# Recurrence of a diagonal LSTM: the input parts of two steps in one product

## The chip, the cores and the metric

The kernel runs on all 8 cores of one Trainium2 chip, each core on its own eighth of the batch, with nothing exchanged between them. The metric is the device time of the slowest core in microseconds. Before the change it is 689.55 us, the median of 3 runs (688.67 to 690.82).

## The reference

The input is an image batch x of 64 x 64 channels x 32 x 32. Three layers follow one another, each added to its input: a diagonal LSTM over the image (group normalisation ahead of it), a bidirectional state-space layer over the 1024 pixels as tokens, and a mixture of experts. The change touches the first layer alone:

```
feat  = itos_w @ skew(gn(x)) + itos_b            # row r is moved right by r columns
for n in range(63):                              # one diagonal per step
    gates = stos_w[:,:,0] @ shift_down(h) + stos_w[:,:,1] @ h + stos_b + feat[n]
    i, g, f, o = split(gates)
    c_new = sigmoid(f) * c + sigmoid(i) * tanh(g)
    h_new = c * sigmoid(o)                       # the old c
```

So a step works on all 32 image rows at once (64 channels, 8 images a core), and pixel (r, w) belongs to step n = r + w. Steps 0 to 31 get more and more rows with a pixel; from step 32 on the first rows are finished and drop out.

## The kernel before, in words

A core has 8 images. The 64 channels of images 0 to 3 lie on partitions 0 to 63 and those of images 4 to 7 on partitions 64 to 127, so every product is made for two halves, `h` = 0 and 1, each with a 64 x 64 weight tile. Columns are (image row, image): 4 columns per row, up to 128. `XN` holds the normalised image as (pixel, image), pixels in rows of 32; the pixels of one diagonal lie 31 pixels apart in it.

For each of the 63 steps (`DIAGS`), TensorE makes four gates (o, i, f, g), in this order of pairs: (o, i), then (f, g) (`GATE_ORDER`). The function `tiles` issues one product for both halves (the matmul call is line 427, so all of this bears the label L427). A gate is the sum of four products in a PSUM bank: the bias (`WB`, times a row of ones in bf16), the x part (`WT` part 0, times a diagonal of `XN`, f32), and two products with h of the step before (`WT` parts 1 and 2, f32). The bank is `GATE_AT`'s: 0 to 3 for the four gates of even steps and 4 to 7 for those of odd ones. A product in f32 shows as two matmul records. Step n's bias and x parts are issued before the wait for `h_ready`, behind step n-1's h products. They wait until the bank's last reader of step n-2 is done: `ig_done` for the pair (o, i), `c_ready` for the pair (f, g).

ScalarE follows with four activations (o at L805, i at L807, f at L809, g at L811), GpSimd with f times c (L1374) and the residual of the diagonal (L1379), VectorE with h = c * o (L1082), i * g in two halves (L1088, into spare columns of the bank of f) and the sum that is the new c (L1092). From step 36 on VectorE also does one piece of set-up work for the next layer after each step, 22 pieces in all. No planner orders this stage: each engine runs its loop over the steps, and semaphores tie them together. All of the next layer's TensorE work waits for the last step. Ahead of the loop, ScalarE (L798) and VectorE (L1034) write two images each of `XN`, and GpSimd fills constants.

## Time and profile before

| what | value |
|---|---|
| median of 3 runs | 689.55 us |
| the profiled execution's own time | 686.8 us |
| its span on the slowest core (core 3) | 685.0 us |
| spans of the 8 cores | 675.4 to 685.0 us |
| TensorE busy over the span | 543.7 us, 79%, 8516 matmuls |
| matmuls of L427 (f32) | 3024, mean 256 ns |
| matmuls of L427 (bf16, bias) | 504, mean 218 ns |
| VectorE, ScalarE, GpSimd busy | 443.2, 321.3, 211.1 us |

All numbers come from one profiled execution on its slowest core; times are microseconds from its first instruction. A matmul's busy time contains its way through the array, and several run at once, so sums of durations say less than the times at which instructions start. PE is TensorE's matmuls, PEld its weight loads, DVE VectorE, ACT ScalarE, POOL GpSimd. The recurrence lies between 39 and 143 us.

### The profile page before, as it was taken

Reading aid. Unit: us, or ns where it says so; the run is one execution under the profiler, and the core shown is the slowest. Engines: PE = TensorE matmul, PEld = TensorE weight load, DVE = VectorE, ACT = ScalarE, POOL = GpSimd, SP = SyncE. Lnnn points to the kernel's source line nnn. Section 1 sums busy time; section 2 is a strip of 40 time slices with the busy share of each in tenths; the row PEclk is TensorE's granted clock in tenths of the full one; section 3 lists DMA queues with packets and bytes.
Section 4 is the critical chain, followed back from the end, with each engine's and each line's share of the span. In section 5 each row is a group of like instructions: output and inputs, shape, how many; then the busy total and the mean of one; then the engine's idle time right before and its main releaser. Section 6 shows DMA issues by size and latency. Waiting matters only on the chain.

```text
span 685.0 us, 19839 instructions; the slowest of 8 cores (675.4 to 685.0 us)
## 1 busy us (share of the span) xinstructions
PE 543.7 (79%) x8516; PEld 341.7 (50%) x8516; DVE 443.2 (65%) x958; ACT 321.3 (47%) x698; POOL 211.1 (31%) x317
## 2 busy tenths in 40 slices
PE   0079997746988899979888998999789879897257
PEld 0068886632455673435466533646653353674142
DVE  0757776542726784868768666876876687684544
ACT  0055553346473367763335685614569560444100
POOL 0124554300444341152324307214340711453100
PEclk9999999756985799989979999898999999799659
DMA  8200001010500100520110023200000420100021
GB/s 221 88 4 4 5 5 48 31 56 0 122 1 1 33 3 2 111 53 21 32 33 3 2 47 77 63 19 16 2 3 15 109 62 0 33 3 3 0 61 32
DMA packets 10024, 24.40 MB, mean 36 GB/s; under 512 B 2360, under 2 KB 5584, under 8 KB 8912
## 3 DMA queue, kind: packets, MB, share of 16 engines
q1 hardware_dynamic: 8400, 21.57, 12.9%
q10 hardware_dynamic: 1536, 1.55, 0.9%
q8 instruction: 67, 1.10, 0.7%
q14 instruction: 21, 0.17, 0.1%
HBM read 6.87 MB, written 3.67 MB: 15 GB/s over the span
## 4 chain that ended last, share of the span: by engine, by line
PE 58%; DVE 21%; ACT 10%; issue 5%; POOL 2%; ACTq 2%; DMA 1%; POOLq 0%; DVEq 0%
PE ps L427 12%; PE ps L514 7%; PE ps L694 6%; DVE sb_work L1316 5%; PE ps L706 4%; PE ps L617 4%; PE ps L536 4%; PE ps L509 3%; PE ps L601 3%; PE ps L715 2%; PE ps L681 2%; PE ps L459 2%; DVE sb_work L1106 2%; DVE sb_work L1194 2%; DVE sb_work L1100 1%
## 5 line engine op out<-in xcount | busy, mean ns | idle before, releaser
L984 ACT ACTIVATE sb_work<-ps 128x512 f32<-128x512 f32 x128 | 67.2, 600 | 73.7 <-PE ps L706 63.4
L427 PE MATMUL ps<-sb_work 64*64 64x36 f32 (+31 forms) x3024 | 89.8, 256 | 11.0 <-issue 10.3
L1316 DVE TENSOR_TENSOR sb_work<-sb_work,ps 128x512 f32<-128x512 f32 x128 | 80.1, 682 | 19.6 <-PE ps L694 18.4
L427 PEld LDWEIGHTS ps<-sb_work 64*64 64x64 f32 x3024 | 78.6, 146 | 16.6 <-issue 11.3
L1443 POOL TENSOR_TENSOR sb_work<-sb_work 128x256 f32<-128x256 f32 x64 | 45.8, 726 | 111.0 <-DVE sb_work L1334 110.9
L1392 POOL TENSOR_TENSOR sb_work<-sb_work,sb_hdelta 128x512 bf16<-128x512 f32 x32 | 37.3, 1201 | 111.6 <-DVE sb_work L1161 111.6
L694 PE MATMUL ps<-sb_work 32*128 32x128 f32 x256 | 52.6, 332 | 17.3 <-DVE sb_work L1316 15.5
L1427 POOL TENSOR_TENSOR sb_work<-sb_work 128x256 f32<-128x256 f32 x64 | 45.5, 733 | 46.4 <-DVE sb_work L1194 46.4
L514 PE MATMUL ps<-sb_work,sb_wc 128*128 128x512 f32 x128 | 57.3, 597 | 0.0
L694 PEld LDWEIGHTS ps<-sb_work 32*128 32x128 f32 x256 | 38.9, 215 | 31.2 <-DVE sb_work L1316 19.1
L1264 DVE TENSOR_TENSOR sb_work<-sb_work,ps 128x512 f32<-128x512 f32 x64 | 41.1, 684 | 19.4 <-PE ps L601 19.4
L1334 DVE SCALAR_TENSOR_TENSOR sb_work<-sb_work,sb_cols,ps 128x256 f32<-128x256 f32 x64 | 30.5, 477 | 28.5 <-PE ps L715 24.9
L1374 POOL TENSOR_TENSOR sb_work<-sb_work 128x128 f32<-128x128 f32 (+30 forms) x62 | 24.6, 397 | 75.1 <-ACT sb_work L811 46.6
L706 PE MATMUL ps<-sb_work 128*32 128x128 f32 x1024 | 43.2, 321 | 4.4 <-DVE sb_work L1334 4.4
L1088 DVE TENSOR_TENSOR ps<-ps,sb_work 64x128 f32<-64x128 f32 (+30 forms) x124 | 33.4, 269 | 18.8 <-ACT sb_work L811 14.9
L459 PE MATMUL ps<-sb_ident,sb_work 128*128 128x128 f32 x128 | 25.6, 349 | 24.1 <-DVE sb_work L1125 20.4
L858 ACT ACTIVATE sb_work<-ps,sb_cols 128x512 f32<-128x512 f32 x48 | 31.5, 685 | 19.0 <-PE ps L514 16.7
L514 PEld LDWEIGHTS ps<-sb_work,sb_wc 128*128 128x128 f32 x128 | 23.4, 189 | 31.6 <-issue 30.9
L706 PEld LDWEIGHTS ps<-sb_work 128*32 128x32 f32 x1024 | 32.1, 128 | 13.1 <-issue 6.4
L805 ACT ACTIVATE ps<-ps 128x128 f32<-128x128 f32 (+31 forms) x63 | 14.8, 236 | 48.5 <-PE ps L427 48.5
L427 PE MATMUL ps<-sb_ones_bf,sb_work 64*64 64x128 bf16 (+31 forms) x504 | 30.7, 218 | 8.1 <-ACT sb_work L798 6.3
L919 ACT ACTIVATE sb_work<-ps 128x512 f32<-128x512 f32 x8 | 4.8, 598 | 68.4 <-PE ps L617 68.4
(173 smaller groups left out, 1078.1 us busy)
## 6 DMA issues: line engine op xcount, KB each, us to landing
sb_work<-sb_work SPq DMA_DIRECT2D x48, 256.0 KB, 4.7
out<-sb_work SPq DMA_DIRECT2D x8, 256.0 KB, 3.2
sb_work<-t_scratch SPq DMA_DIRECT2D x3, 512.0 KB, 3.6
sb_work<-in_x SPq DMA_DIRECT2D x4, 256.0 KB, 7.5
sb_work<-in_x ACTq DMA_DIRECT2D x4, 256.0 KB, 6.6
t_scratch<-sb_work SPq DMA_DIRECT2D x1, 768.0 KB, 5.8
sb_reset<-in_reset SPq DMA_DIRECT2D x1, 512.0 KB, 7.4
sb_work<-in_share_of SPq DMA_DIRECT2D x1, 512.0 KB, 6.9
```

The source lines that it names most:

```text
L427: ins = mm(to, w, rhs[rows], start=start, stop=stop, skip_group_check=True, tile_position=(C * h, C * (h ^ GATE_AT[g][3])))
L459: t = nc.tensor.transpose(dst[:, Q * (k % KH):Q * (k % KH + 1)], src[:, Q * k:Q * k + Q], ident[:])
L514: ins = mm(o, wc[:, e, jj, 0:DI], xs[:, a:a + HALF], start=jj == 0, stop=jj == 1)
L694: ins = mm(ps[:, 4, Q * q:Q * q + Q], BCS[p0:p0 + 32, b, Q * c:Q * c + Q], C4[p0:p0 + 32, q, Q * c:Q * c + Q], start=True, stop=True, tile ...
L706: ins = mm(ps[hs, bank, ys], XDT[:, q, c, hs], LMS[k % 2][:, q, h, :], start=q % 2 == 0, stop=k == 0, skip_group_check=True, tile_position ...
L984: do(LMS[k % 2][:, q, :, :], ps[:, q, :].rearrange("p (h t) -> p h t", h=HEADS), ACT.Exp, bias=0.0).then_inc(exp_done.sem, 1)
L1088: tt(ig[mine], gate(GATE_I, n, h, N), GG[par][other, 0:N], ALU.mult).then_inc(ig_done, 1)
L1264: tt(XW[i % NST], XD[:, b, HALF * u:HALF * u + HALF], ps[:, 4 + i % 2, :], ALU.mult).then_inc(scaled.sem, 1)
L1316: tt(LM[:, q, :, :], LM[:, q, :, :], ps[:, 4, Q * q:Q * q + Q].unsqueeze(1).to_broadcast([P, HEADS, Q]), ALU.mult).then_inc(m_done.sem, 1)
L1392: tt(V[:, k, :, :], W2[:, Q * k:Q * k + Q].unsqueeze(1).to_broadcast([P, HEADS, Q]), hdelta[:].unsqueeze(2).to_broadcast([P, HEADS, Q]), A ...
L1427: tt(hv(XDEC[:, k % 2, 2 * e:2 * e + 2, :]), hv(XDT[:, 2 * e:2 * e + 2, c, :]), ZT[:, c, 2 * e:2 * e + 2, HEADS:2 * HEADS].unsqueeze(3).to ...
L1443: tt(SZ[:, qs, cs], SZ[:, qs, cs], XC[:, qs, cs], ALU.mult).then_inc(yg_done.sem, 1)
```

## The change

The x parts and biases are made for two steps of the same parity, n and n+2, in one product of up to 256 columns. Each gate and parity still has one bank, but now with two slots of 128 columns side by side, one for n and one for n+2. Step n issues the inputs of only one pair of gates: (o, i) where n//2 is even, (f, g) where it is odd; the first two steps issue both. The number of columns stays about the same; the number of input matmuls and weight loads is halved. For the one access pattern to serve both diagonals, the rows of `XN` become 34 pixels wide with two zeros in front, and zeros stand behind the last row. The product i * g moves to columns 256 and up of the bank of f. The waits keep their semaphores and numbers.

```diff
@@ -146,6 +146,8 @@
             return cols[a:b, n:n + 1]
 
         WORK = 47900
+        XN_ROW = WD + 2
+        XN_T = (XN_ROW - 1) * (HT + 1) + DIAGS + 1 + 3
         work = sb("work", [P, WORK])
         ps = ctx.enter_context(nc.psum_tensor("ps", [P, 8, HALF], F32))
         top = [0]
@@ -161,7 +163,10 @@
         WT = carve(3 * NGATE * C).rearrange("p (s m) -> p s m", s=3)
         pairavg = carve(P)
         state0 = carve(2 * (HT + 1)).rearrange("p (v r) -> p v r", v=2)
-        XN = carve(G4 * T).rearrange("p (t b) -> p t b", b=G4)
+
+        XNS = carve(XN_T * G4)
+        XN = XNS.rearrange("p (t b) -> p t b", b=G4)
+        XN_ROWS = XNS[:, 0:HT * XN_ROW * G4].rearrange("p (r w b) -> p r w b", r=HT, b=G4)
 
         Hs = [carve((HT + 1) * G4) for _ in range(2)]
         Cs = [carve(COLS) for _ in range(2)]
@@ -327,17 +332,25 @@
 
 
         GATE_COL = {GATE_O: 0, GATE_F: C, GATE_I: 2 * C, GATE_G: 3 * C}
-        GATE_AT = {GATE_O: (0, 4, 0, 0), GATE_F: (1, 4, 0, 0), GATE_I: (2, 4, 0, 1), GATE_G: (3, 4, 0, 1)}
+
+
+        GATE_AT = {GATE_O: (0, 0, 0), GATE_F: (1, 1, 0), GATE_I: (2, 0, 1), GATE_G: (3, 1, 1)}
+        IG_AT = 2 * COLS
         GATE_ORDER = ((GATE_O, GATE_I), (GATE_F, GATE_G))
         XN_ACT = 2
-        INITS = 5
+        INITS = 7
         SETUP_FROM = 36
 
         def gate(g, n, h, N):
 
-            bank, step, col0, swap = GATE_AT[g]
-            at = C * (h ^ swap)
-            return ps[at:at + C, bank + step * (n % 2), col0:col0 + N]
+            at = C * (h ^ GATE_AT[g][2])
+            return whole_gate(g, n, N)[at:at + C]
+
+        def whole_gate(g, n, N):
+
+            bank, phase, _ = GATE_AT[g]
+            col0 = COLS * ((n // 2 + phase) % 2)
+            return ps[:, 4 * (n % 2) + bank, col0:col0 + N]
 
         def span(n):
 
@@ -418,36 +431,51 @@
             pe.wait_ge(gb_step, 8)
             pe.wait_ge(xn_ready, G4)
 
-            def tiles(n, s, g, rhs, N, start, stop):
+            def tiles(w, g, to, rhs, start, stop):
 
                 for h in range(2):
                     rows, m = slice(C * h, C * h + C), slice(GATE_COL[g], GATE_COL[g] + C)
-                    to = gate(g, n, h, N)
-                    w = WB[rows, m] if s is None else WT[rows, s, m]
-                    ins = mm(to, w, rhs[rows], start=start, stop=stop, skip_group_check=True,
-                             tile_position=(C * h, C * (h ^ GATE_AT[g][3])))
+                    ins = mm(to(h), w[rows, m], rhs[rows], start=start, stop=stop, skip_group_check=True,
+                             tile_position=(C * h, C * (h ^ GATE_AT[g][2])))
                 return ins
+
+            def inputs(n, two):
+
+
+                if n >= 2:
+
+                    pe.wait_ge(*((ig_done, 2 * (n - 1)) if two == GATE_ORDER[0] else (c_ready, n - 1)))
+                (r0, r1), steps = span(n), 1 if n + 2 >= DIAGS or (n < 2 and two == GATE_ORDER[1]) else 2
+                index = lambda m: (XN_ROW - 1) * span(m)[0] + m + 2
+                rows = max(min(HT, m + 1) - span(m)[0] for m in (n, n + 2)[:steps])
+                step = (index(n + 2) - index(n)) * G4 if steps == 2 else G4
+                at = XN[:, index(n), :]
+                x = bass.AP(at.tensor, at.offset, [at.ap[0], [step, steps], [(XN_ROW - 1) * G4, rows], [1, G4]])
+
+                def to(g, N):
+                    bank, phase, swap = GATE_AT[g]
+                    c0 = COLS * ((n // 2 + phase) % 2)
+                    return lambda h: ps[C * (h ^ swap):C * (h ^ swap) + C, 4 * (n % 2) + bank, c0:c0 + steps * COLS].rearrange(
+                        "p (s m) -> p s m", m=COLS)[:, :, 0:N]
+
+                N = G4 * max(r1 - r0, rows)
+                for g in two:
+                    tiles(WB, g, to(g, N), ones_bf[:, 0:N].unsqueeze(1).to_broadcast([P, steps, N]), True, False)
+                for g in two:
+                    tiles(WT[:, 0, :], g, to(g, G4 * rows), x, False, False)
 
             for n in range(DIAGS):
                 r0, r1 = span(n)
                 N, H = G4 * (r1 - r0), Hs[n % 2]
-                inside = min(HT, n + 1) - r0
-                a = (WD - 1) * r0 + n
-                for two in GATE_ORDER:
-                    if n >= 2:
-
-                        pe.wait_ge(*((ig_done, 2 * (n - 1)) if two == GATE_ORDER[0] else (c_ready, n - 1)))
-                    for g in two:
-                        tiles(n, None, g, ones_bf[:, 0:N], N, True, False)
-                    for g in two:
-                        tiles(n, 0, g, XN[:, a:a + (WD - 1) * (inside - 1) + 1:WD - 1, :], G4 * inside, False, False)
+                for two in GATE_ORDER if n < 2 else GATE_ORDER[n // 2 % 2:][:1]:
+                    inputs(n, two)
                 if n:
                     pe.wait_ge(h_ready, n)
                 for two in GATE_ORDER:
                     for g in two:
-                        tiles(n, 1, g, H[:, G4 * (r0 + 1):G4 * (r1 + 1)], N, False, False)
+                        tiles(WT[:, 1, :], g, lambda h: gate(g, n, h, N), H[:, G4 * (r0 + 1):G4 * (r1 + 1)], False, False)
                     for g in two:
-                        tiles(n, 2, g, H[:, G4 * r0:G4 * r1], N, False, True).then_inc(gate_mm, 1)
+                        tiles(WT[:, 2, :], g, lambda h: gate(g, n, h, N), H[:, G4 * r0:G4 * r1], False, True).then_inc(gate_mm, 1)
             pe.wait_ge(c_ready, DIAGS - 1)
             pe.wait_ge(gate_done, 4 * DIAGS)
             pe.wait_ge(w_loaded, W_ALL)
@@ -795,20 +823,21 @@
             act.preload_act_table_set(GATESET)
             act.wait_ge(gn_ready, 1)
             for b in range(XN_ACT):
-                do(XN[:, :, b], X[:, b, :], ACT.Identity, scale=RSTD[:, b:b + 1], bias=SHIFT[:, b:b + 1]).then_inc(xn_ready, 1)
+                do(XN_ROWS[:, :, 2:XN_ROW, b], X[:, b, :].rearrange("p (r w) -> p r w", r=HT), ACT.Identity, scale=RSTD[:, b:b + 1], bias=SHIFT[:, b:b + 1]).then_inc(xn_ready, 1)
             for n in range(DIAGS):
                 r0, r1 = span(n)
                 N, par = G4 * (r1 - r0), n % 2
+                to = lambda g: whole_gate(g, n, N)
                 act.wait_ge(gate_mm, 4 * n + 1)
                 if n >= 2:
                     act.wait_ge(c_ready, n - 1)
-                do(ps[:, 4 * par, 0:N], ps[:, 4 * par, 0:N], ACT.Sigmoid, bias=0.0).then_inc(gate_done, 1)
+                do(to(GATE_O), to(GATE_O), ACT.Sigmoid, bias=0.0).then_inc(gate_done, 1)
                 act.wait_ge(gate_mm, 4 * n + 2)
-                do(ps[:, 4 * par + 2, 0:N], ps[:, 4 * par + 2, 0:N], ACT.Sigmoid, bias=0.0).then_inc(gate_done, 1)
+                do(to(GATE_I), to(GATE_I), ACT.Sigmoid, bias=0.0).then_inc(gate_done, 1)
                 act.wait_ge(gate_mm, 4 * n + 3)
-                do(SF[par][:, 0:N], ps[:, 4 * par + 1, 0:N], ACT.Sigmoid, bias=0.0).then_inc(gate_done, 1)
+                do(SF[par][:, 0:N], to(GATE_F), ACT.Sigmoid, bias=0.0).then_inc(gate_done, 1)
                 act.wait_ge(gate_mm, 4 * n + 4)
-                do(GG[par][:, 0:N], ps[:, 4 * par + 3, 0:N], ACT.Tanh, bias=0.0).then_inc(gate_done, 1)
+                do(GG[par][:, 0:N], to(GATE_G), ACT.Tanh, bias=0.0).then_inc(gate_done, 1)
             act.wait_ge(h_ready, DIAGS)
             act.wait_ge(setup_step, SETUP)
             def norm_square(t, n):
@@ -1031,7 +1060,7 @@
             stt(SHIFT, ps[:, 4, 0:G4], -1.0, RSTD, ALU.mult, ALU.mult).then_inc(gn_ready, 1)
             dve.wait_ge(gn_ready, 1)
             for b in range(XN_ACT, G4):
-                ts(XN[:, :, b], X[:, b, :], RSTD[:, b:b + 1], SHIFT[:, b:b + 1], ALU.mult, ALU.add).then_inc(xn_ready, 1)
+                ts(XN_ROWS[:, :, 2:XN_ROW, b], X[:, b, :].rearrange("p (r w) -> p r w", r=HT), RSTD[:, b:b + 1], SHIFT[:, b:b + 1], ALU.mult, ALU.add).then_inc(xn_ready, 1)
 
 
             def setup_weights():
@@ -1071,7 +1100,7 @@
                 r0, r1 = span(n)
                 N, par = G4 * (r1 - r0), n % 2
                 c, c_new = Cs[par][:, G4 * r0:G4 * r1], Cs[1 - par][:, G4 * r0:G4 * r1]
-                so, ig = ps[:, 4 * par, 0:N], ps[:, 4 * par + 1, COLS:COLS + N]
+                so, ig = whole_gate(GATE_O, n, N), ps[:, 4 * par + 1, IG_AT:IG_AT + N]
 
                 if n:
                     dve.wait_ge(c_ready, n)
@@ -1354,6 +1383,8 @@
             nc.gpsimd.memset(ones_bf[:], 1.0).then_inc(init_done, 1)
             for H in Hs:
                 nc.gpsimd.memset(H[:, 0:G4], 0.0).then_inc(init_done, 1)
+            nc.gpsimd.memset(XN_ROWS[:, :, 0:2, :], 0.0).then_inc(init_done, 1)
+            nc.gpsimd.memset(XNS[:, HT * XN_ROW * G4:XN_T * G4], 0.0).then_inc(init_done, 1)
             pool.wait_ge(rec_loaded, REC_ALL)
             spread = lambda v: state0[:, v, 0:HT].unsqueeze(2).to_broadcast([P, HT, G4])
             rows_of = lambda a: a.rearrange("p (r b) -> p r b", b=G4)
```

## Rows read from the trace of the kernel before

**Rows 1.** Windows by stage: window, length, busy per engine (instructions), granted clock, DMA share, GB/s.

```profile
47.30:60.74 13.44, 13.37 (x512) 11.86 (x504) 10.63 (x37) 7.90 (x37) 6.19 (x18) 1.00 0.02 5
60.74:90.87 30.13, 28.83 (x1069) 26.15 (x1065) 22.47 (x77) 16.67 (x77) 15.82 (x38) 1.00 0.02 5
90.87:102.50 11.63, 10.30 (x406) 9.04 (x399) 8.33 (x30) 5.72 (x30) 6.16 (x14) 1.00 0.02 5
102.50:142.64 40.14, 30.06 (x1333) 26.75 (x1324) 23.79 (x117) 14.14 (x96) 14.36 (x48) 0.84 0.12 39
```

**Rows 2.** Chain of waits, 60 to 143 us: start, length, what.

```profile
92.91 0.39 issue
...
118.92 1.56 issue
```

**Rows 3.** Windows between such pieces, L427 alone: length, PE (x), PEld (x), clock, DMA.

```profile
97.30:101.02 3.72, 3.33 (x128) 2.90 (x128) 1.00 0.02 4
...
104.75:108.75 4.00, 3.05 (x128) 2.60 (x128) 1.00 0.03 6
...
104.75:105.90 1.15, 1.15 (x57) 1.13 (x56) 1.00 0.02 7
...
135.68:139.68 4.00, 3.39 (x129) 3.29 (x129) 0.50 0.19 53
```

**Rows 4.** DMA queues, 60.29 to 139.68 and 105.95 to 106.05 us: packets, MB, share.

```profile
q8 instruction: 21, 0.34, 2.0%
...
q8 instruction: 1, 0.02, 84.6%
```

**Rows 5.** Timeline, VectorE and TensorE, steps 19 to 21: start, length, instruction.

```profile
71.53 0.29 DVE L1082 TENSOR_TENSOR sb_work<-sb_work,ps 128x128 f32<-128x128 f32 x1
...
72.83 0.29 DVE L1092 TENSOR_TENSOR sb_work<-ps,sb_work 128x128 f32<-128x128 f32 x1
73.15 0.29 DVE L1082 TENSOR_TENSOR sb_work<-sb_work,ps 128x128 f32<-128x128 f32 x1
...
73.17 0.25 PE L427 MATMUL ps<-sb_ones_bf,sb_work 64*64 64x128 bf16 x4
...
74.55 0.29 DVE L1082 TENSOR_TENSOR sb_work<-sb_work,ps 128x128 f32<-128x128 f32 x1
```

**Rows 6.** Timeline, VectorE, steps 52 and 53.

```profile
125.77 0.20 DVE L1082 TENSOR_TENSOR sb_work<-sb_work,ps 128x44 f32<-128x44 f32 x1
...
126.77 0.20 DVE L1082 TENSOR_TENSOR sb_work<-sb_work,ps 128x40 f32<-128x40 f32 x1
...
127.66 0.30 DVE L1060 TENSOR_TENSOR sb_work<-sb_work,sb_bpart 128x144 f32<-128x144 f32 x1
```

**Rows 7.** Timeline, TensorE, input pairs at 128 and at 40 columns.

```profile
88.78 0.25 PE L427 MATMUL ps<-sb_ones_bf,sb_work 64*64 64x128 bf16 x4
...
89.07 0.43 PE L427 MATMUL ps<-sb_ones_bf,sb_work 64*64 64x128 bf16 x4
...
125.45 0.21 PE L427 MATMUL ps<-sb_ones_bf,sb_work 64*64 64x40 bf16 x4
...
125.69 0.21 PE L427 MATMUL ps<-sb_ones_bf,sb_work 64*64 64x40 bf16 x4
```

**Rows 8.** Timeline, TensorE, the clock at 0.50: the starts of two steps.

```profile
132.55 0.22 PE L427 MATMUL ps<-sb_ones_bf,sb_work 64*64 64x24 bf16 x4
...
133.94 0.22 PE L427 MATMUL ps<-sb_ones_bf,sb_work 64*64 64x20 bf16 x4
```

**Rows 9.** Timeline, TensorE, step 1: bias and x part.

```profile
41.32 0.35 PE L427 MATMUL ps<-sb_ones_bf,sb_work 64*64 64x128 bf16 x4
41.43 0.36 PE L427 MATMUL ps<-sb_work 64*64 64x8 f32 x8
```

**Rows 10.** Timeline, GpSimd and ScalarE ahead of the loop.

```profile
19.82 0.30 POOL L1360 COPY sb_work<-sb_work 128x128 f32<-128x128 f32 x1 [18.35 <-DMA sb_work<-in_pairavg]
...
34.78 4.13 ACT L798 ACTIVATE sb_work<-sb_work 128x1024 f32<-128x1024 f32 x2
```

## The prediction

> **What bounds the kernel now.** I read five views. The windows of the recurrence first [rows 1]: from the end of step 3's h to the end of step 62's it takes 47.30 to 142.64, 95.3 us of the span of 685.0, and nothing else of weight runs beside it. By stage a step costs 13.44/9 = 1.49 us (steps 4 to 12), 30.13/19 = 1.59 (13 to 31), 11.63/7 = 1.66 (32 to 38) and 40.14/24 = 1.67 (39 to 62). That is odd: from step 32 on a step has fewer columns each time (124 down to 4), and its products, activations and multiplies all get shorter, but the step does not.
>
> The chain of waits says why [rows 2]: between stretches of TensorE products stand pieces called "issue", time in which TensorE waits for nothing that the profile shows, 0.39 to 1.56 us each. The windows cut at the ends of these pieces [rows 3] hold 128 matmuls and 128 weight loads each (up to two more where one lies across an edge), 256 TensorE instructions, whatever the step does; from 97.30 to 139.68 there are eleven, the first and the last of which are shown, 42.38/11 = 3.85 us each. The last has the clock at 0.50 and at most 16 columns where the first has 100 and more, and takes 4.00 against 3.72. The DMA view of 60.29 to 139.68 has 21 packets on the queue of kind "instruction", 0.34 MB, so 16 KB each [rows 4]: one for each 256 instructions. So from about 60 us on TensorE runs out of instructions once per block and waits for the next. 256 instructions are 256/112 = 2.29 steps (3528 matmuls and as many loads over 63 steps are 56 and 56 a step), and 3.85/2.29 = 1.68: the time of a late step is that of its instructions' delivery.
>
> What a step would take without it is seen where no pause falls. At 128 columns the h multiply starts at 71.53 and, two steps on, at 74.55: 3.02 us, 1.51 a step [rows 5]. The loop there is TensorE, ScalarE's tanh, VectorE's two products, sum and h: the sum ends at 72.83 + 0.29 = 73.12 and h follows at 73.15. With 40 to 44 columns one step without a pause is 125.77 to 126.77, 1.00 [rows 6].
>
> The Trainium skill ("Runtime: NRT & Kernel Launch", Instruction fetch mechanics) says that instructions come in 16 KiB blocks of 256, with which the rows agree, and that crossing a block is mostly hidden, since dispatch is slower than the refill. By that half of the rule the change would give next to nothing; the trace disagrees, with pauses of 0.39 to 1.56 us [rows 2], and I go by the trace. It is a rival below.
>
> **The change part by part.**
> Instructions. A step had 8 bias matmuls and 16 for the x part (8 products of two passes each), with a load each: 48 instructions, beside 64 for the two h products. After it has one pair of gates for two steps: 4 + 8 matmuls with loads, 24 instructions. So 88 a step in place of 112. Over the recurrence 3024 input instructions become about 65*24 = 1560 (the first two steps issue both pairs): 1464 fewer, 5.7 blocks.
>
> Columns. They stay: a product of 256 columns replaces two of 128. In the rising half the x products cover two rows (8 columns) more than needed, by the rate below 0.02 us: nothing. The rate: in step 31 a gate pair's bias and x part at 128 columns lie between 88.78 and 89.07, 0.29 us, with runs of 4 elements in the source, and at 40 columns between 125.45 and 125.69, 0.24 [rows 7]. So 128 columns more cost up to 0.29, and a doubled pair takes about 0.55; two at 40 columns (0.48) become one at 80, about 0.26. Bounds for what the trace doesn't show, a three-level access pattern of 256 columns: 0.40 (if it also saves issue time) to 0.85 us (if reading runs of four were to halve the rate of the x part). I take 0.55, since the source is already read in such runs at no loss.
>
> Late steps (39 to 62). Before, 24*112/256 = 10.5 blocks, 40.14 us. After, 24*88/256 = 8.25 blocks at 3.85 us: 31.8, a gain of 8.4. What is late next: the step itself. VectorE also does one piece of set-up after each step from 36 to 57, such as 0.30 us behind the sum and ahead of the next h [rows 6]; the pauses hide part of it today. The delivery would allow 3.85/2.91 = 1.32 a step, a step of the loop needs 1.0 and up to 0.3 of set-up, so the two are near each other and some pauses will fall on the loop's late legs. I give back 1.0 us: 7.4 gained. Bounds: blocks at 4.01 and 2 us back, 5.0; blocks that no longer bind at all, a step at 1.2, 11.3. With the clock at 0.50 (from 130 us) a step is 1.39 us of pure TensorE work, 132.55 to 133.94 [rows 8]; of its 112 instructions 24 are gone after, and with them 24/112 of the time or 0.3: 1.1, under 1.32. The clock's fall costs the new kernel no more than the old.
>
> Middle (32 to 38). Delivery at 1.32 no longer binds; the step shrinks from 1.51 to 1.32 over these seven, mean 1.44 with a little for the wait below: 10.1 in place of 11.63, a gain of 1.5 (0.7 to 2.0).
>
> Full width (13 to 31). A block now lasts 2.91*1.51 = 4.4 us, over 3.85, so no pause is left. In its place comes a wait. The wide product of gates f and g (in steps 4k+2 and 4k+3) waits for the sum of the step before last, as it did, but it is now up to 0.55 us long and nothing of the other pair stands before it. Queued behind it are this step's h products; who waits for those is ScalarE's sigmoid and then h. From the end of the sum (73.12) it is 0.05 us to the start of those inputs (73.17), and h ends at 73.44, so with the same 0.05 the h products could start at 73.49: 0.32 us are free [rows 5]. At step 20 (184 columns, between 0.29 at 128 and 0.55 at 256) the wide pair takes 0.41, late by 0.1; at 31 it is late by 0.2. Of four steps in a row two pay in full, and these share one loop: 0.03 to 0.05 a step on average, so 1.49 to 1.51 becomes 1.53. 19*1.53 = 29.1 against 30.13: a gain of 1.0 (from -0.5, if each late product is paid once per step, to 1.8).
>
> Steps 4 to 12: the x part is narrow, the free 0.32 us hold it, there are no pauses: 0. In the first steps TensorE is full; two of them issue a bias of 256 columns where 128 would do for now. The narrow one takes 41.32 to 41.43, 0.11 us [rows 9], so 0.2 us are lost.
>
> Rest. The 34-wide input rows have the same element counts for the two normalisations on ScalarE (34.78, 4.13 us, [rows 10]) that release TensorE at 39.05; the two new memsets (256 and 272 elements) go on GpSimd ahead of 19.82, up to which it has waited 18.35 us for a DMA [rows 10]: 0. Without that cover they would cost no more than two copies of 128 columns, 0.6. ScalarE and VectorE read the same columns from other addresses, 0. The wait numbers are the same; no DMA of the kernel moves, all just start earlier. Behind the recurrence the same instructions follow in the same order; only where blocks end shifts: 0, +-1.
>
> Sum: 0.2 - 1.0 - 1.5 - 7.4 = -9.7 us. The profiled execution is 686.8 us (span 685.0 and 1.8 around it), so 677.1; the median of the runs shown is 689.55, 2.75 above that. Every core runs the same recurrence, so the slowest moves as the others: 689.55 - 9.7 = 679.85, said as 679.8.
>
> **Rivals.**
> (1) The pauses shrink less. For: a pause ends some time after its packet, and a block that is asked for only when a part of the last one is used up would come later when the steps per block grow. Of the block from 104.75 to 108.75 the packet starts near 106.0 [rows 4]: 113 instructions go in the first 1.15 us [rows 3], and the pause ends 2.75 us behind the packet's start. If this first part grew with 112/88 to 1.5, a block would take 4.2, the late steps 34.6 + 1.0, a gain of 4.5, and the sum is about -7; with the full-width steps and the set-up at their dear ends it is down to -2.1: 682.5 to 687.4. Against: blocks took 3.73 to 4.0 with long steps, short steps and the half clock alike.
> (2) The pauses go entirely, since the lead gathered in the slow steps lasts to the end: late steps at 1.2 us and cheaper: -13 to -15, 675 to 677. Against: they stand at steps of 1.0 us.
> (3) Delivery is hidden and the pauses belong to something else that comes every 3.7 to 4 us: then only the half-clock steps gain, 6*0.2, less 1.0 for the wait and 0.2 at the start: 0 +- 2, 689.5. Against: 128 and 128 in every window. This is what the rule of the Trainium skill named above would leave.
> (4) Slower: the pauses stay, per step, and TensorE has lost its slack. Place: the f and g products behind the sum, steps 13 to 45. Price: 0.1 to 0.2 us late in two of four steps with nothing to absorb it, 33*0.075 = 2.5, and if the access pattern reads at half rate 0.32 more in each, 4 to 6: 692 to 695. It decides from the point where the wide pair takes over 0.32 us and the blocks' pauses don't fall under today's. For: that wait is on the loop by [rows 5]. Against: the pauses go with the instruction count.
>
> **How the numbers follow.** My forecast (-13 to -7.5) 0.63, (1) 0.19, (2) 0.05, (3) 0.06, (4) 0.07. A measurement here tells a change from none at about 0.3%, 2.1 us. Faster 0.87, same 0.06, slower 0.07. The range 675 to 685.5 holds the forecast and most of (1) and (2), a little over 8 in 10; its ends are the sum with all terms cheap (0.2 - 1.8 - 2.0 - 11.3 = -14.9) and with the dear ones near -4.5.
>
> **What would show it.** The windows of the recurrence: 7784 matmuls in all in place of 8516; its length from the end of step 3's h 85 to 87 us in place of 95.3; in the chain of waits the "issue" pieces start at about step 36 rather than 15 and are some 8, not 15; between them still 128 and 128, in 3.7 to 4.0 us; 21 to 23 instruction packets by the recurrence's end where 27 stood. In steps 13 to 31, TensorE's h products starting 0.1 to 0.2 us behind h in two of four steps. Wrong would be: pauses as long and as many per step as before; blocks of well over 4.1 us; bias and x parts of 256 columns over 0.6 us; or a recurrence shorter by nine with the rest longer by as much.

## The result, and the profile after

The changed kernel takes 680.0 us (median of 4 runs, 679.75 to 681.25), the kernel before 690.2 beside it (4 runs, 688.7 to 691.7). The ratio is 0.9854, 95% interval 0.9828 to 0.988: faster by 1.5%, 10.2 us against the 9.7 forecast. In some executions the cores of a die are granted a lower clock and the time is longer; a ratio here is that of the fast executions alone, a median that of all. This result is from one chip. On two others the ratio was 0.998 and 0.995, with 1 inside the interval, although the recurrence was shorter there too; the last experiment is about that.

The profiled execution is 679.75 us with a span of 677.9. Its slowest core is 6 (core 3 in the profile before). The two profiled executions are only 7.05 us apart, since the one of the kernel before, 686.8, lay 3.4 under its median.

Windows of the recurrence on core 6, cut as in [rows 1] (steps 4 to 12, 13 to 31, 32 to 38, 39 to 62), with the same columns:

```profile
45.60:59.19 13.59, 12.60 (x396) 10.40 (x396) 10.64 (x36) 8.05 (x38) 6.21 (x18) 1.00 0.02 6
59.19:88.01 28.82, 28.52 (x836) 22.61 (x836) 22.47 (x77) 16.58 (x77) 15.89 (x38) 1.00 0.02 4
88.01:98.10 10.09, 10.00 (x316) 7.52 (x308) 8.25 (x30) 5.77 (x30) 6.20 (x14) 1.00 0.02 4
98.10:127.91 29.81, 26.53 (x1052) 21.72 (x1044) 23.41 (x116) 13.83 (x95) 14.19 (x48) 0.87 0.16 52
```

Read the second column: 13.59, 28.82, 10.09 and 29.81 us where [rows 1] have 13.44, 30.13, 11.63 and 40.14. 95.3 us have become 82.3. VectorE (fifth column), ScalarE and GpSimd are as busy as before in each stage; only TensorE has fewer instructions, and the step no longer stands still while its work shrinks.

The windows between the pauses, line 438 alone (line 427 before), which answer [rows 3]:

```profile
112.39:116.12 3.73, 3.00 (x128) 2.32 (x128) 1.00 0.04 10
116.12:119.57 3.45, 2.65 (x128) 2.21 (x128) 1.00 0.06 19
119.57:123.30 3.73, 3.56 (x128) 3.27 (x128) 0.59 0.32 104
123.30:127.31 4.01, 3.56 (x130) 3.48 (x129) 0.50 0.20 53
```

There are still 128 matmuls and 128 weight loads between one pause and the next, in 3.45 to 4.01 us. But these four windows are all: the first pause now ends at 112.39, in step 50, where [rows 2] had them from 92.91 on and, more seldom, before. Steps 39 to 49 take the same 13.39 us on each of the eight cores, 1.22 a step, without a pause.

Idle time of TensorE in the recurrence by what ended it: us, times, the longest. After:

```profile
PE ps L438 <- issue: 1.3, 5, 0.4
PEld ps L438 <- issue: 1.9, 5, 0.5
PEld ps L438 <- DVE sb_work L1111: 10.3, 34, 0.6
```

and before:

```profile
PE ps L427 <- issue: 11.7, 15, 1.6
PEld ps L427 <- issue: 19.3, 16, 6.3
```

Fifteen pauses with 11.7 us have become five with 1.3. (Over the eight cores, 11 to 16 pauses with 7.6 to 11.7 us have become 2 to 5 with 0.6 to 2.3.) What TensorE waits for now is the h product of VectorE (line 1111), which is the loop itself. The DMA queue that carried 27 packets of kind "instruction" from 39 us to the end of the recurrence carries 21, first before and then after:

```profile
q8 instruction: 27, 0.44, 1.9%
...
q8 instruction: 21, 0.34, 1.6%
```

The chain of waits after shows the loop unbroken at full width, and a late pause:

```profile
64.51 0.30 DVE sb_work L1121
64.84 0.30 DVE sb_work L1111
65.18 0.68 PE ps L438 x16
65.88 0.26 ACT ps L834
...
115.78 0.34 issue
```

Sum, h, the h products, sigmoid: each starts 0.02 to 0.04 us behind the one before it.

### The profile page after: what moved, and what is told of

Same layout as the page of the kernel before. It is cut to its first block, busy times and chain, and to the rows that moved or that the text cites. A ratio compares the mean times of both kernels' runs of the same rounds, so it can differ in the third digit from the quotient of the medians.

```text
span 677.9 us, 18377 instructions; the slowest of 8 cores (664.7 to 677.9 us)
## 1 busy us (share of the span) xinstructions
PE 544.6 (80%) x7784; PEld 333.4 (49%) x7784; DVE 442.0 (65%) x958; ACT 320.5 (47%) x698; POOL 211.6 (31%) x319
## 3 DMA queue, kind: packets, MB, share of 16 engines
q10 hardware_dynamic: 1536, 1.55, 0.9%
HBM read 6.87 MB, written 3.67 MB: 16 GB/s over the span
## 4 chain that ended last, share of the span: by engine, by line
PE 56%; DVE 22%; ACT 11%; issue 4%; POOL 2%; ACTq 2%; DMA 1%; POOLq 0%; DVEq 0%
PE ps L438 8%; PE ps L542 7%; PE ps L722 6%; PE ps L734 5%; PE ps L645 4%; PE ps L564 4%; DVE sb_work L1345 4%; PE ps L743 3%; PE ps L629 3%; PE ps L537 3%; PE ps L709 2%; PE ps L487 2%; DVE sb_work L1135 2%; DVE sb_work L1223 2%; DVE sb_work L1129 1%
## 5 line engine op out<-in xcount | busy, mean ns | idle before, releaser
L438 PE MATMUL ps<-sb_work 64*64 64x128 f32 (+31 forms) x2536 | 82.7, 268 | 3.3 <-issue 1.3
L438 PEld LDWEIGHTS ps<-sb_work 64*64 64x64 f32 x2536 | 67.3, 143 | 13.9 <-DVE sb_work L1111 10.3
L722 PE MATMUL ps<-sb_work 32*128 32x128 f32 x256 | 54.2, 339 | 16.0 <-DVE sb_work L1345 14.2
L722 PEld LDWEIGHTS ps<-sb_work 32*128 32x128 f32 x256 | 40.2, 221 | 30.6 <-DVE sb_work L1345 18.2
L1363 DVE SCALAR_TENSOR_TENSOR sb_work<-sb_work,sb_cols,ps 128x256 f32<-128x256 f32 x64 | 30.5, 477 | 34.7 <-PE ps L743 30.3
L734 PE MATMUL ps<-sb_work 128*32 128x128 f32 x1024 | 45.6, 333 | 2.9 <-DVE sb_work L1363 2.9
L1117 DVE TENSOR_TENSOR ps<-ps,sb_work 64x128 f32<-64x128 f32 (+30 forms) x124 | 33.4, 269 | 13.4 <-ACT sb_work L840 9.1
L734 PEld LDWEIGHTS ps<-sb_work 128*32 128x32 f32 x1024 | 33.5, 132 | 12.1 <-issue 6.8
L542 PEld LDWEIGHTS ps<-sb_work,sb_wc 128*128 128x128 f32 x128 | 23.4, 189 | 31.6 <-issue 30.9
L743 PE MATMUL ps<-sb_work 32*32 32x128 f32 x896 | 36.0, 307 | 0.0
L1437 POOL TENSOR_TENSOR sb_work<-sb_work 128x1024 f32<-128x1024 f32 x8 | 18.7, 2366 | 51.2 <-DVE sb_work L1219 51.2
```

The source lines that it names most:

```text
L438: ins = mm(to(h), w[rows, m], rhs[rows], start=start, stop=stop, skip_group_check=True, tile_position=(C * h, C * (h ^ GATE_AT[g][2])))
L542: ins = mm(o, wc[:, e, jj, 0:DI], xs[:, a:a + HALF], start=jj == 0, stop=jj == 1)
L722: ins = mm(ps[:, 4, Q * q:Q * q + Q], BCS[p0:p0 + 32, b, Q * c:Q * c + Q], C4[p0:p0 + 32, q, Q * c:Q * c + Q], start=True, stop=True, tile ...
L734: ins = mm(ps[hs, bank, ys], XDT[:, q, c, hs], LMS[k % 2][:, q, h, :], start=q % 2 == 0, stop=k == 0, skip_group_check=True, tile_position ...
L743: ins = mm(ps[hs, bank, ys], ST[hs, q, :], ED[hs, q, Q * c:Q * c + Q], start=False, stop=True, skip_group_check=True, tile_position=(32 * ...
```

## The experiments

My theory: TensorE is held by the supply of its instructions, some 3.6 to 3.9 us per 256, and the change helps by issuing fewer of them. Rivals: what helps is the wide product itself (W), or the new placement in PSUM and in the padded rows (P). Stage times are the mean of the 8 cores of one profiled execution, worked out from the ends of the h multiplies in the trace. The experiments ran on other chips than the first comparison, so their times in all are set beside runs on the same chip:

| kernel | instructions a step | us per step, 13 to 31 | 32 to 38 | us, steps 39 to 62 | us, step 3 to 62 (cores) |
|---|---|---|---|---|---|
| before | 112 | 1.60 | 1.58 | 38.9 | 93.9 (91.8 to 95.3) |
| layout kept, products split | 112 | 1.64 | 1.57 | 38.5 | 94.9 (92.0 to 96.9) |
| wide, 24 tiny products added | 112 | 1.64 | 1.51 | 40.5 | 96.2 (93.7 to 98.5) |
| wide biases, split x | 104 | 1.53 | 1.44 | 36.7 | 89.3 (87.8 to 91.5) |
| split biases, wide x | 96 | 1.52 | 1.44 | 32.8 | 85.3 (84.5 to 86.6) |
| after | 88 | 1.52 | 1.44 | 29.7 | 82.2 (81.3 to 82.6) |
| set-up moved | 88 | 1.52 | 1.50 | 30.5 | 83.5 (82.3 to 84.5) |
| no x part of f and g | 80 | 1.49 | 1.41 | 29.5 | 81.2 (80.8 to 81.8) |
| no biases | 80 | 1.50 | 1.48 | 29.5 | 81.9 (81.2 to 82.5) |
| biases in the activations | 80 | 1.64 | 1.55 | 31.6 | 88.1 (87.7 to 88.9) |

**Layout kept, products split again: 112 instructions a step.**

```diff
-for g in two:
-    tiles(WB, g, to(g, N), <ones, steps x N>, True, False)
-for g in two:
-    tiles(WT[:, 0, :], g, to(g, G4 * rows), x, False, False)
+for k in range(steps):
+    for g in two:
+        tiles(WB, g, slot(g, k, N), ones_bf[:, 0:N], k == 0, False)
+for k in range(steps):
+    for g in two:
+        tiles(WT[:, 0, :], g, slot(g, k, G4 * rows), xk, False, False)
```

> The changed kernel with its layout, its slots, its waits and its place for the inputs of steps n and n+2, but every bias and x product is made for one step alone again: 112 TensorE instructions a step as before, in place of 88. Theory S (TensorE is supplied with 256 instructions per some 3.8 us, and the count alone matters): the recurrence from step 3's h to step 62's is back at 93 to 95 us (82.3 in the changed kernel), late steps at 1.6 us, pauses called issue of 0.4 to 1.5 us from about 60 us on, time 688 to 691. Rival P (the gain comes from where the inputs are issued and what they wait for): stays near 82 to 85 us and 680 to 683.

Measured: as before in each stage of the table, within 1.0 us over the recurrence; 704.1 us (4 runs) beside 702.4 of the kernel before (7 runs) on that chip. (My 688 to 691 for the time in all took the first chip's level for granted.) Windows of its slowest core, steps 13 to 31 and 39 to 62:

```profile
61.62:92.84 31.22, 29.58 (x1072) 26.08 (x1065) 22.42 (x77) 17.05 (x78) 15.84 (x38) 1.00 0.02 5
...
103.61:142.46 38.85, 29.95 (x1311) 26.77 (x1300) 23.62 (x117) 14.12 (x94) 13.98 (x48) 0.81 0.12 40
```

and pieces of its chain of waits:

```profile
119.12 1.31 issue
120.42 3.17 PE ps L438 x128
...
126.65 0.95 issue
...
130.13 1.47 issue
```

It has the banks, the rows of 34 and the places of the changed kernel, and the times and pauses of the old one. P falls: placement gives nothing.

**Wide products kept, 24 instructions added: 112 a step again.**

```diff
+for k in range(3):
+    for g in two:
+        tiles(WB, g, <columns 504:508 of the gate's bank>, ones_bf[:, 0:4], False, False)
```

> The changed kernel, wide products kept, plus 12 bias-shaped matmuls of 4 columns a step (24 instructions with their loads), written to unused columns: 112 a step, while the columns hardly grow. S: as slow as split112 within 2 us, recurrence 92 to 96 us, pauses back at every 256th instruction. Rival W (the gain is that wide products take less of TensorE's own time): 12 starts of some 0.015 us are 0.2 us a step in time that is mostly free, so 82 to 86 us.

Measured: 40.5 us for the late steps, 704.8 in all in one execution. Windows of core 1, steps 13 to 31 and 39 to 62:

```profile
61.04:90.72 29.68, 29.62 (x1056) 26.06 (x1056) 22.41 (x76) 16.56 (x77) 15.85 (x38) 1.00 0.02 5
...
101.15:141.04 39.89, 31.37 (x1340) 28.40 (x1331) 23.94 (x116) 14.54 (x96) 14.13 (x48) 0.77 0.12 39
```

Products of 4 columns, which write where nobody reads, take the whole gain away: late steps are 10.8 us longer than after's, and 1.6 longer than in the kernel before. This decides against W. The count of instructions is what costs.

**Only one of the two kinds wide: 104 and 96 a step.** The first splits the x products alone, the second the bias products alone, each with its half of the first diff.

> Of the change only the biases are made for two steps at once, the x parts one by one: 104 instructions a step. S: 24 late steps are 9.75 blocks of 3.8 us, 37 us (29.7 in the changed kernel, 39 before), and the middle keeps part of its pauses: recurrence 88 to 91 us. P: 82 to 84.

> Of the change only the x parts are made for two steps at once, the biases one by one: 96 instructions a step. S: 24 late steps are 9 blocks of 3.7 to 3.8 us, 33 to 34 us, the stage of steps 13 to 31 as in the changed kernel (1.52 a step): recurrence 85 to 87 us. P, or a gain that belongs to the x products alone: 82 to 83.

Measured: 696.8 us in all with 104 instructions (one execution) and 693.95 with 96 (two). The window of steps 39 to 62 on core 0 of the first:

```profile
98.18:136.14 37.96, 31.12 (x1224) 28.32 (x1216) 23.97 (x116) 15.03 (x95) 14.13 (x48) 0.75 0.12 41
```

and on core 1 of the second:

```profile
97.56:131.71 34.15, 28.63 (x1127) 24.11 (x1120) 23.48 (x116) 14.25 (x95) 14.35 (x48) 0.79 0.14 46
```

With 112, 104, 96 and 88 instructions the late steps take 38.5 to 38.9, 36.7, 32.8 and 29.7 us: per 256 instructions 3.67 to 3.71, 3.76, 3.65 and 3.60; with the tiny products added it is 3.86. So one price of 3.6 to 3.9 us fits all. With 88 it is in part the loop's price: steps 39 to 49 have no pause (3.54 us per 256), and only 50 to 62 do (3.65). From step 13 to 38 the kernel with 104 has the times of the one with 88, since there the loop binds; I had expected pauses to be left in steps 32 to 38.

The kernel with 104 shows one thing more. In steps 39 to 47 it takes 3.38 us per 256 and in steps 48 to 55 4.39. The first is little less than the 3.45 us of the shortest block between two pauses in any trace, so TensorE ran hardly faster there than supply can follow, and little can have been fetched ahead. The second holds a block that came late. On core 6, line 438 alone, columns as in [rows 3]:

```profile
108.31:112.04 3.73, 2.65 (x129) 2.23 (x129) 1.00 0.02 4
112.04:114.93 2.89, 2.58 (x128) 2.18 (x128) 1.00 0.76 271
114.93:117.41 2.48, 0.14 (x7) 0.01 (x2) 1.00 0.03 7
```

The first row is a usual block. The next one, 112.04 to 117.41, takes 5.37 us. Its 128 matmuls and 128 loads are issued by 114.93, while the kernel's own write of finished image rows to memory (768 KB to `t_scratch`) keeps the DMA engines 76% busy; the instruction packet starts only at 114.93, 2.9 us behind the pause where 1.0 to 1.3 is usual, and TensorE stands for most of the 2.5 us that follow. On all eight cores this block takes 4.83 to 5.37 us. From there on the clock is lower too, which adds to the 4.39.

In all traces of this case together, 497 blocks lie between two pauses. 428 of them take 3.45, 3.73 or 4.00 us. Of the packets, 39 start more than 1.9 us behind the pause, and in each case the kernel's own transfers kept the DMA engines at least 30% busy until then (60% in the mean). The reverse does not hold: many packets start on time beside such transfers. No run moves a transfer, so that the transfer is what delays the packet is read from the traces and not shown by an experiment.

**No x products for gates f and g: 80 a step.**

```diff
-for g in two:
+for g in (two if two == GATE_ORDER[0] else ()):
     tiles(WT[:, 0, :], g, to(g, G4 * rows), x, False, False)
```

> The changed kernel without the x parts of the gates f and g, so another result; 80 instructions a step on average, and the inputs that wait for the sum are the biases alone (0.1 us and not 0.3 to 0.55). If the wide f and g products behind the sum delay the full-width steps as the prediction says, steps 13 to 31 fall from 1.516 us to 1.47 to 1.49; if those steps are bound by the loop through the h products alone, they stay at 1.51. Late steps fall in both cases, to 1.15 to 1.2.

Measured: 29.5 us for the late steps. The window of steps 13 to 31 on core 4:

```profile
58.24:86.47 28.23, 27.12 (x756) 20.40 (x756) 22.45 (x77) 16.56 (x77) 15.83 (x38) 1.00 0.02 4
```

At full width the wide product of f and g therefore costs 0.03 us a step (1.516 against 1.486). In the late steps I had expected 1.15 to 1.2 us a step; it is 1.23. Eight instructions fewer bring 0.2 us against the changed kernel's 29.7, or 1.4 against the 30.9 that it took on this chip, where a gain by 88 to 80 would be 2.7.

**Set-up moved from behind the sum to behind the h multiply, every second step from step 5 on.**

```diff
-SETUP_FROM = 36
+SETUP_FROM = 5
...
+if n >= SETUP_FROM and n % 2:
+    next(setup, None)
 if n < DIAGS - 1:
...
-if n >= SETUP_FROM:
-    next(setup, None)
```

> The changed kernel with VectorE's 22 pieces of set-up moved: behind the h multiply of the odd steps 5 to 47, where VectorE waits about 0.25 us for the tanh, and no longer between the sum and the next h of steps 36 to 57. If the set-up is exposed in the late steps as the prediction says, steps 39 to 62 lose 1 to 3 us (from 29.8 to 27 to 29), less what pieces over 0.25 us cost in the wide steps (up to 1): time 0 to 2.5 us under the changed kernel's. Rival: late steps are held by the supply of instructions alone, and it is equal or 1 us slower.

Measured: no stage is shorter than in the table's row for after, and the late steps are 0.4 us shorter than the 30.9 of the changed kernel on this chip. In all it is 692.35 us (7 runs, 679 to 715) beside 692.0 of the changed kernel (12 runs, 690 to 719), a scatter in which 1 or 2 us cannot be seen. The windows of steps 32 to 38 and 39 to 62 on its slowest core:

```profile
88.92:99.38 10.46, 10.19 (x316) 7.62 (x308) 9.01 (x32) 5.83 (x30) 6.43 (x14) 1.00 0.02 4
99.38:130.83 31.45, 25.36 (x1052) 20.98 (x1044) 21.66 (x101) 13.87 (x95) 14.08 (x48) 0.92 0.15 49
```

Fifteen VectorE instructions fewer in the last stage (101 against 116) do not bring the 1 to 3 us that I had expected. But the set-up was on the path. The chain of waits of the changed kernel holds this piece in step 50:

```profile
112.27 0.64 DVE sb_share_of L1082
```

Step 50 takes 1.54 us on each core of the changed kernel and 1.06 with the set-up moved. Steps 39 to 50 together fall from 14.9 to 14.4 us, but steps 51 to 62 rise from 14.8 (15.9 on this chip) to 16.1: instructions come no faster, and what one step wins the next pauses take back. So the rival was right, and a piece on VectorE costs nothing in steps where TensorE will wait for instructions anyway. In steps 32 to 38 the large piece now falls behind the h of step 31, and step 32 takes 1.91 us for 1.51.

**Biases as an operand of the four activations: no bias products, 80 a step.**

```diff
-do(to(GATE_O), to(GATE_O), ACT.Sigmoid, bias=0.0).then_inc(gate_done, 1)
+do(to(GATE_O), to(GATE_O), ACT.Sigmoid, bias=BCOL[:, 0, 0:1]).then_inc(gate_done, 1)
...
-    tiles(WB, g, to(g, N), <ones, steps x N>, True, False)
```

> The changed kernel without the bias products: ScalarE adds the biases in its four activations (a bias per partition), and the x product is the first into its bank. 80 TensorE instructions a step in place of 88, and each wide pair 0.1 us shorter. If what is left of the supply limit and of the late f and g inputs still counts: steps 13 to 31 from 1.516 to 1.49 to 1.50, steps 39 to 62 from 30 to 28.5 to 29.5, recurrence 80.5 to 82 us, time 0.5 to 2 us under the changed kernel's on the same chip. Rival: the loop through the engines holds all steps by now and ScalarE's bias operand costs something: recurrence 82 to 84, no gain.

Measured: 697.1 us (8 runs, 686 to 715) beside 690.25 of the changed kernel (12 runs). The recurrence takes 88.1 us against 82.2, outside both ranges that I had given. Windows of steps 13 to 31 and 39 to 62 and two activations of a full step, core 1:

```profile
60.54:91.60 31.06, 28.75 (x760) 20.73 (x760) 22.45 (x76) 21.86 (x78) 15.83 (x38) 1.00 0.01 4
...
102.47:134.03 31.56, 26.37 (x960) 20.64 (x952) 23.39 (x116) 21.73 (x97) 14.12 (x48) 0.90 0.15 48
...
72.55 0.34 ACT L834 ACTIVATE ps<-ps,sb_work 128x128 f32<-128x128 f32 x1 [0.45 <-PE ps L439]
...
73.32 0.38 ACT L840 ACTIVATE sb_work<-ps,sb_work 128x128 f32<-128x128 f32 x1
```

The same two in the changed kernel:

```profile
70.32 0.26 ACT L834 ACTIVATE ps<-ps 128x128 f32<-128x128 f32 x1 [0.51 <-PE ps L438]
...
70.93 0.27 ACT L840 ACTIVATE sb_work<-ps 128x128 f32<-128x128 f32 x1
```

A bias from SBUF makes the activation 0.08 and 0.11 us longer (0.26 to 0.34, 0.27 to 0.38). Such activations lie on the loop, and the step is 0.12 longer (1.64 against 1.52), although it issues eight instructions fewer. The Trainium skill ("ScalarE: Activation LUTs", What ACT_TABLE_LOAD costs) gives about 93 ns for each such pointer operand, and the rows agree.

**No biases at all: 80 a step,** the kernel above without its ScalarE price.

```diff
-    tiles(WB, g, to(g, N), <ones, steps x N>, True, False)
-for g in two:
-    tiles(WT[:, 0, :], g, to(g, G4 * rows), x, False, False)
+    tiles(WT[:, 0, :], g, to(g, G4 * rows), x, True, False)
```

> The changed kernel with the bias products left out and nothing in their place (another result): 80 TensorE instructions a step, wide pairs 0.1 us shorter, ScalarE's activations as short as before (0.26 us at 128 columns, 0.34 in actbias). If the loop h products - activations - products and sum - h is what holds the steps now, and actbias lost only by its longer activations: steps 13 to 31 at 1.49 to 1.50 (1.516 in the changed kernel, 1.636 in actbias), steps 39 to 62 at 28 to 29 us (30, 31.6), recurrence 80 to 81.5. Rival: actbias lost by the x products opening the banks, or by something else in TensorE: then it is at 84 to 88 as well.

Measured: recurrence 81.9 us, its late steps 29.5. On core 4, steps 13 to 31 and 39 to 62:

```profile
59.59:88.05 28.46, 27.88 (x760) 20.83 (x760) 22.46 (x76) 16.52 (x77) 15.85 (x38) 1.00 0.02 4
...
98.10:127.94 29.84, 24.56 (x960) 19.41 (x952) 23.39 (x116) 13.48 (x95) 14.29 (x48) 0.94 0.15 51
```

The late steps missed the 28 to 29 us I had expected, although this core issues 92 matmuls fewer than after's (960 against 1052). Two things hold them. Steps 39 to 49 take 13.4 us, as with 88 instructions: there the loop binds. And in the steps behind them the pauses have not gone; TensorE's idle time on this core by what ended it, and then the block before the longest pause with the one before it, line 438 alone:

```profile
PE ps L438 <- issue: 2.3, 3, 1.4
...
115.28:119.00 3.72, 2.89 (x128) 2.38 (x128) 1.00 0.02 4
119.00:121.14 2.14, 1.89 (x93) 1.62 (x94) 1.00 0.58 191
121.14:123.83 2.69, 1.01 (x48) 0.79 (x44) 1.00 0.11 31
```

The block from 119.00 to 123.83 takes 4.83 us. Its packet starts at 121.14, behind transfers that kept the DMA engines 58% busy, and the pause at its end is 1.4 us long. Every core with this kernel has such a block, of 4.55 to 4.83 us. So supply still costs it 1.0 to 2.4 us of pauses, by late packets, and a price per 256 cannot simply be carried on below 88. The 1.48 of steps 32 to 38 in the table is a matter of the clock: cores 4 to 7 have 1.44 as after's, cores 0 to 3, granted 0.81 there, 1.51.

Set against the kernel with biases on ScalarE, 81.9 to 88.1, the bias operand alone costs 6.2 us.

**The two kernels again, on other chips.** The same files, for the rest behind the recurrence.

> The changed kernel once more, beside runs of the kernel before on the same chip, since two of three cores of the first comparison differed more behind the recurrence than in it. Theory: ratio 0.983 to 0.988 whatever this chip's level; recurrence from step 3's h to step 62's 82 to 83 us on every core; what follows it between 535 and 560 us by the core's granted clock. Rival (the change lengthens the rest by some 2 us, by the places at which blocks of instructions end): the rest is longer than the kernel before's at the same granted clock.

> The kernel before once more, for a profile of this chip: recurrence 92 to 96 us, and a rest that spreads over the cores as the changed kernel's does (theory), or stays under 543 us on all (rival: only the changed kernel has the long ones).

> The changed kernel beside actbias on one chip: recurrence 82 to 84 us; median 9 to 11 us under the kernel before's.

Measured on a second chip: 692.0 for the changed kernel (12 runs) and 702.2 for the one before (17 runs); the ratio of the comparison is 0.998, 0.993 to 1.002. On a third: 690.25 (12) and 692.2 (17), 0.995, 0.990 to 1.001. The intervals include no change. I had expected 0.983 to 0.988 on the second and 9 to 11 us between the medians on the third, and missed both. The scatter (690.8 to 723.0 before, 689.6 to 718.6 after, on the second chip) is larger than the gain. The recurrence itself is 94.5 us before on the second chip (there is no profile of that kernel on the third), and 83.3 and 84.1 after. The 84.1 contains two cores of 87.5 us, which were granted a clock of 0.81 in it and took 1.64 us a step at full width; the other six have 82.9. What scatters is the rest, with the clock granted there. One stretch of the kernel before, core 1 of its execution on the second chip:

```profile
200.00:330.00 130.00, 120.37 (x1241) 73.80 (x1241) 84.54 (x160) 69.69 (x119) 44.09 (x47) 0.75 0.13 30
```

and core 3 of the profile first read:

```profile
200.00:330.00 130.00, 115.75 (x1268) 68.72 (x1266) 91.37 (x169) 67.81 (x114) 45.13 (x47) 0.88 0.13 30
```

Granted clock 0.75 against 0.88, 1241 matmuls against 1268 and VectorE 84.5 us busy against 91.4. Compared core by core at like mean clock (0.885 to 0.905 over the span), the changed kernel's cores are 9 us shorter on both chips (679.3 to 670.2 and 678.6 to 669.4 in the mean), and some 10 us at 0.84 to 0.87. On the third chip there are executions of both kernels in which no core fell under 0.87: 11 of the kernel before with a median of 691.0 us, and 3 of the changed one with 680.7, the 10 us of the first chip. But the changed kernel had fewer of them. On the second chip 14 of 17 executions before and 12 of 12 after had a core under 0.87, on the third 6 of 17 and 9 of 12, and one such core sets the time. By so few executions this is a tendency; whether the change causes it is not shown.

## Why the prediction came out, point by point

**The mechanism was right:** supply of instructions, one block of 256 at a time. The four counts and the padded kernel show it. The count of matmuls came out too, 7784.

**Start:** forecast +0.2, measured +0.11 (2.27 us from the first matmul to step 0's h, then 2.38). Steps 4 to 12: forecast 0, measured +0.02 in the mean of the cores.

**Steps 13 to 31:** forecast -1.0; -1.3 between the two profiled cores, -1.6 in the mean of 8. The wait of the wide f and g products was forecast at 0.03 to 0.05 a step, and without their x part it is 0.03. Timeline of steps 30 and 31, VectorE and TensorE:

```profile
86.06 0.30 PE L438 MATMUL ps<-sb_ones_bf,sb_work 64*64 64x256 bf16 x4
...
86.16 0.29 DVE L1111 TENSOR_TENSOR sb_work<-sb_work,ps 128x128 f32<-128x128 f32 x1 [0.15 <-ACT ps L834]
...
87.55 0.28 PE L438 MATMUL ps<-sb_ones_bf,sb_work 64*64 64x248 bf16 x4
```

The wide pair starts at 86.06 behind the sum, h ends at 86.45, and the h products start at 86.67 instead of 0.05 behind it: late by 0.2, as forecast for this step.

**Steps 32 to 38:** forecast -1.5; -1.5 between those cores, -1.0 in the mean.

**Steps 39 to 62: the mis-sized term.** Forecast -7.4, measured -10.3 and in the mean -9.2. I had 8.25 blocks at 3.85 us and 1.0 us back, 32.8; it is 29.7. The failing parts: 3.85 was one core's price, and the mean of the eight is 3.71, so 30.6, 1.2 less. The 1.0 us for set-up was added to the blocks, as if the two followed one another. Set-up did come to light (0.5 us in step 50), but instructions went on arriving meanwhile, and the later pauses were shorter by as much, as the run with the set-up moved shows; the two overlap. And I let blocks bind from step 36 or so, while steps 39 to 49 were held by the loop, at 1.22 us where 3.71 a block would make 1.28: 0.6 of the remaining 0.9; the steps behind them, at 1.25, are the rest. So there are 5 pauses, not some 8, the recurrence is 82.3 us, not 85 to 87, and rival (2) (no pauses at all) was half true. The step at a clock of 0.50 came out: forecast 1.1 us, and step 61 takes 1.11 on every core; before, steps 60 and 62 took 1.37.

**The rest behind the recurrence: a term I put at 0, +-1.** The recurrence is 11.8 us shorter in the mean of the cores, the median time only 10.2. From the end of step 62 to the end of the span the mean core took 538.9 before and 542.8 after, and the slowest 542.4 and 550.0. Windows of after, from 330 us to the end, on core 6:

```profile
330.00:678.00 348.00, 291.33 (x3467) 170.41 (x3458) 233.15 (x452) 157.13 (x262) 102.54 (x120) 0.86 0.12 29
```

and on core 1:

```profile
330.00:664.70 334.70, 278.68 (x3439) 162.54 (x3438) 231.37 (x446) 156.43 (x260) 101.56 (x119) 0.90 0.13 30
```

Nearly the same work takes 348 us at a clock of 0.86 and 335 at 0.90. Cores 3, 6 and 7 are the long ones, with mean clocks of 0.88 to 0.89, the others of 0.89 to 0.90. My sign of being wrong, a rest longer by as much as the recurrence is shorter, was thus partly there: between the two slowest cores the recurrence is 13.0 us shorter and the rest 7.6 longer. But the rest follows the clock and not the kernel. The kernel before had such cores in its second profiled execution (rest 543 to 561 us). A straight line through the rest of its 16 profiled cores against the clock that each was granted in it gives an estimate for a core at that clock; the cores of the changed kernel lie 1.3 us above it in the mean of one execution and 1.6 and 1.5 below it in the two others. So the change does not lengthen the rest at a given clock by more than this scatter. Whether it leads to the lower clock more often stays open, as said above. That the time came out within 0.5 us is luck: 2.1 us too little gain in the recurrence met 1.6 us lost behind it.

**The rivals.** (1), blocks coming later with fewer instructions a step: the windows are 3.45 to 4.01 us and the packets start 1.05 to 1.14 us behind the pause on core 6, where 1.0 to 1.3 was usual before, so no. Late blocks do exist, for the other reason named above. The prediction said that blocks took 3.73 to 4.0 us; the eleven windows that it counted hold one of 4.28, the one with the large transfer in it:

```profile
116.21:120.49 4.28, 2.68 (x129) 2.24 (x129) 1.00 0.50 182
```

(3), delivery hidden: no; the half of the rule of the Trainium skill ("Runtime: NRT & Kernel Launch", Instruction fetch mechanics) by which a crossing is mostly hidden holds after the change up to step 49, and not before the change. By these runs an estimate of the border is 256 in 3.7 us, 69 a microsecond. (4), slower by the wait: it is there, at 0.03 us a step.

**Two sums.** The dear end of (1) was given as -2.1; its terms give 0.2 + 0.5 - 0.7 - 3.5 = -3.5. The dear end of the range was given as near -4.5; its terms give 0.2 + 0.5 - 0.7 - 5.0 = -5.0, before the 1 us allowed for the rest. Neither changes the reading of the result.

## What to carry to other kernels

Where a loop's steps keep their length while their work shrinks, count an engine's instructions between the idle pieces that nothing explains: equal counts mean that supply binds, and then every instruction costs the same, however small. Merging two small products pays even at equal columns, until the loop of data binds (here at about 88 a step, for steps of 1.2 us and more). Below that, fewer instructions bring little, and a saving there must not cost the engine on the loop 0.1 us. Take such a price as a mean over the cores. Work of another engine that runs while TensorE waits for instructions is not to be added to that wait. And set the DMA traffic beside the long blocks: a transfer of the kernel may be what holds the instruction packet back.

A gain in one stage is judged by that stage on every core. Here the recurrence took 82 to 84 us on three chips against 94 and 94.5 on two, while the time of the slowest core moved with the clock granted in the other 540 us, and on two of them hid the gain.

## What the runs showed of the hardware that I had not expected

A block of 256 TensorE instructions between two pauses takes 3.45, 3.73 or 4.00 us in 428 of 497 cases, in every kernel with pauses and at granted clocks of 0.50 to 1.00: steps of 0.28 us. I have no run that shows where the steps come from. An instruction packet can start 2 to 3 us behind the pause while the kernel's own transfers fill the DMA engines, and its block then takes up to 5.37 us; with fewer instructions a step this did not go away. And behind the recurrence nearly the same instructions take 335 or 348 us with the clock granted at 0.90 or 0.86, on cores of one execution.
